# Two chained graph networks on one core: the last groups of the second network interleaved after the loop, and a GpSimd sum and a VectorE mask moved inside it

### What does this kernel compute?

```python
def layernorm(x, gamma, beta):
    mu = jnp.mean(x, axis=-1, keepdims=True); var = jnp.var(x, axis=-1, keepdims=True)
    return (x - mu) * jax.lax.rsqrt(var + EPS) * gamma + beta
# first network: three layers
mask = adjacency_matrix.astype(jnp.float32) + jnp.eye(n, dtype=jnp.float32) > 0
for l in range(attn_w.shape[0]):
    si = x @ attn_w[l, :d]
    sj = x @ attn_w[l, d:]
    scores = si[:, :, None] + sj[:, None, :] + attn_b[l]
    scores = jnp.where(scores >= 0, scores, 0.2 * scores)
    attn = jax.nn.softmax(jnp.where(mask, scores, -jnp.inf), axis=-1)
    h = layernorm(x + jnp.einsum('bij,bjd->bid', attn, x), g1[l], beta1[l])
    ff = jax.nn.gelu(h @ W1[l] + b1[l], approximate=False) @ W2[l] + b2[l]
    x = layernorm(h + ff, g2[l], beta2[l])
# second network: one layer of attention
h = jnp.einsum('bnf,of->bno', graph_input, W)
e = jax.nn.leaky_relu(h @ a1 + jnp.swapaxes(h @ a2, 1, 2), negative_slope=ALPHA)
attn = jax.nn.softmax(jnp.where(adj == 0, NEG_INF, e), axis=2)
h_prime = jax.nn.elu(jnp.einsum('bnm,bmf->bnf', attn, graph_input))
# around them
h = jnp.maximum(_layernorm(x), 0.0); x = x + first_network(h, adj)
h = jnp.maximum(_layernorm(x), 0.0); return x + second_network(h, adj)
```

### Which lines change?

The extra windows go: the loop ends with window 95 (`walk`). What is left follows in a written-out order on each engine, in which the steps of the last four groups (0 to 3 of the last turn) alternate. Each of them has its own masks, scores, probabilities and outputs (`late_...`), in buffers that are free by then, and two score banks, two banks for the turned probabilities and two pairs of banks for the sums take turns. The late additions into x1 of slots 2 and 3, the product of stage 95 with its gain, and the output additions of groups 2 and 3 are on VectorE; the output additions of groups 0 and 1 stay on GpSimd.

In the loop, GpSimd's sum into x1 moves from the end of a window to the next one, behind `kcol` and, where a new group's mask is made in that window, behind that mask. The mask moves to step 0, right behind the score dots and ahead of the second network's maxima and of the first `glo`. GpSimd's product with `rows[:, l, 2]` moves ahead of the small operations for a new group's first norm.

```diff
...
     assert L == 3 and MF == 8 and ITERS >= 4
-    LAST = 3 * GROUPS + LAG1 + 2
+    END = ITERS - 1
+    LATE = PER - 1
...
             for k in range(PER):
                 window(it, k)
-        for k in range(LAST + 1 - (ITERS - 1) * PER):
-            window(ITERS - 1, k)
+        for k in range(PER):
+            window(END, k)
+    def at_end(it, k):
+        return isinstance(it, int) and it == END and k == LATE
...
+        late_e = [le1, e1, half(xs[3], 0), e1]
+        late_pt = [lpts, pts, half(xs[3], 1), pts]
+        late_mask = [mask1, mask0[0], mask0[1], mask0[2]]
+        late_adj = [adj1, adjin, adj1,
+                    hth[0][:].rearrange("p c t -> p (c t)").bitcast(I32).rearrange("p (b j) -> p b j", j=P)]
+        late_max = [lnmax, nmax, lnmax, nmax]
+        late_sum = [lrsum, rsum, lrsum, rsum]
+        late_inv = [lrinv, kcol, lrinv, kcol]
+        late_ob = [ob[0], ob[1], wide(ghi, 0), wide(ghi, 1)]
+        late_ea = [ea, xs[0], wide(glo, 0), wide(glo, 1)]
+        score_bank = [psT, psH[1], psT, psH[1]]
+        turn_bank = [psG[0], psH[2], psG[0], psH[2]]
+        sum_banks = [(psH[0], psG[1]), psY, (psH[0], psG[1]), psY]
         stage_w = [g[:].rearrange("p a b -> p (a b)").bitcast(F32) for g in (ghi, glo)]
...
+            def late_scores(q):
+                pe.wait_ge(l_cols, group(END, q, 2, 1))
+                pe.wait_ge(mask1_ok, group(END, q, 1, 1))
+                if q >= 2:
+                    pe.wait_ge(l_max, group(END, q - 2, 1, 1))
+                score_rows(late_cols[q], late_mask[q], l_sj, score_bank[q])
...
+            def late_sums(q):
+                pe.wait_ge(l_pt_ok, group(END, q, 1, 1))
+                if q in (0, 2):
+                    pe.wait_ge(l_low, group(END, max(q - 2, -1), 2, 2))
+                    pe.wait_ge(l_high, group(END, max(q - 2, -1), 2, 2))
+                if q == 1:
+                    pe.wait_ge(r_ok, stage(END, LATE, 2, 2))
+                if q == 3:
+                    pe.wait_ge(l_low, group(END, 1, 2, 2))
+                    pe.wait_ge(l_high, group(END, 1, 2, 2))
+                for b in range(GB):
+                    last = pe.matmul(sum_banks[q][b // 2][:, b % 2 * D:(b % 2 + 1) * D], late_pt[q][:, b, :],
+                                     late_hl[q][:, b, :], start=True, stop=True)
+                    if b % 2:
+                        last.then_inc(l_agg, 1)
...
             walk(pe, window)
+            ffn2(END, LATE, MF - LAG2)
+            late_scores(0)
+            for c in range(MF - LAG2 + 1, MF):
+                ffn2(END, LATE, c)
+            late_scores(1)
+            late_turn(0)
+            late_sums(0)
+            late_scores(2)
+            late_turn(1)
+            late_sums(1)
+            late_turn(2)
+            late_scores(3)
+            late_sums(2)
+            late_turn(3)
+            late_sums(3)
...
+            def late_norm(q):
+                act.wait_ge(l_small, group(END, q, 4, 4))
+                norm(late_hl[q], x1[q], late_ln[q], ACT.Relu).then_inc(l_relu, 1)
+            def late_kink(q):
+                act.wait_ge(l_sj, group(END, q, 1, 1))
+                act.wait_ge(l_cols, group(END, q, 2, 2))
+                kink(late_rl[q], late_cols[q][:, GB:2 * GB], score_bank[q]).then_inc(l_kink, 1)
...
+            def late_high(q):
+                for h in range(2):
+                    act.wait_ge(l_low, group(END, q, 2, h + 1))
+                    if h == 0 and q < 2:
+                        act.wait_ge(out_st[q], END * (16 * SLOTS // 2))
+                    for b in (2 * h, 2 * h + 1):
+                        last = act.activation(late_ob[q][:, b, :], sum_banks[q][h][:, b % 2 * D:(b % 2 + 1) * D],
+                                              ACT.Relu, scale=late_inv[q][:, b:b + 1])
+                    last.then_inc(l_high, 1)
+                act.activation(late_ea[q][:], late_ea[q][:], ACT.Exp).then_inc(l_ea, 1)
...
             walk(act, window)
+            late_norm(1)
+            late_kink(0)
+            late_exps(0)
+            late_norm(2)
+            late_copy(0)
+            late_kink(1)
+            act.wait_ge(ln2_small, stage(END, LATE, 4, 4))
+            norm(rr, rr, ln2, ACT.Identity).then_inc(n2_ok, 1)
+            late_exps(1)
+            late_copy(1)
+            late_kink(2)
+            late_norm(3)
+            late_exps(2)
+            late_high(0)
+            late_copy(2)
+            late_kink(3)
+            late_exps(3)
+            late_high(1)
+            late_copy(3)
+            late_high(2)
+            late_high(3)
...
@@ -788,14 +936,14 @@
                     if step == 0 and has(it, k + 2):
                         score_half(it, k + 2, 0, q - (phase <= 1))
                         score_half(it, k + 2, 1, q - (phase <= 1))
-                    if step == 0 and l1 and phase == 2:
-                        dve.wait_ge(l_kink, group(it, q, 1, 1))
-                        scores_and_max(lrl, lv, lnmax).then_inc(l_max, 1)
-                    if step == 1 and has(it, k + 2) and layer(k + 2) == 0:
+                    if step == 0 and has(it, k + 2) and layer(k + 2) == 0:
                         g = (k + 2) // PER * SLOTS + (k + 2) % PER
                         dve.wait_ge(adj_in, group(it, g, 16, 16))
                         dve.tensor_tensor(mask0[g % SLOTS][:], adjin[:], neg_eye[:].rearrange("p (a j) -> p a j", a=1)
                                           .broadcast_to((P, GB, P)), ALU.is_le).then_inc(mask0_ok, 1)
+                    if step == 0 and l1 and phase == 2:
+                        dve.wait_ge(l_kink, group(it, q, 1, 1))
+                        scores_and_max(lrl, lv, lnmax).then_inc(l_max, 1)
                     if step == 1 and has(it, k + 1):
                         for b in range(GB):
...
@@ -849,6 +997,8 @@
                         stats(xin, st0, 0, GB).then_inc(p_stats, 1)
                         dve.wait_ge(p_stats, group(it, g, 2, 1))
                         mean_var(st0, mv0).then_inc(p_stats, 1)
+                    if step == 5 and at_end(it, k):
...
+            def late_stats(q):
+                dve.wait_ge(x_ok, stage(END, 2 * SLOTS + q, 2, 2))
+                stats(x1[q], late_st[q], 0, GB).then_inc(l_stats, 1)
+                dve.wait_ge(l_stats, group(END, q, 2, 1))
+                mean_var(late_st[q], late_mv[q]).then_inc(l_stats, 1)
...
+            def late_dots(q, h):
+                if h == 0:
+                    dve.wait_ge(l_relu, group(END, q, 1, 1))
+                    dve.wait_ge(l_cols, group(END, q - 1, 2, 2))
+                spare = (late_rl, late_v)[h][q][:].rearrange("p b j -> p (b j)").bitcast(BF16)
+                dot_scores(late_hl[q], (uu[:, 1, :], uu[:, 0, :]), h, late_cols[q],
+                           spare.rearrange("p (b d) -> p b d", d=D)).then_inc(l_cols, 1)
...
+            def late_low(q):
+                dve.wait_ge(l_probs, group(END, q, 1, 1))
+                if q >= 2:
+                    dve.wait_ge(l_high, group(END, q - 2, 2, 2))
+                dve.reciprocal(late_inv[q][:], late_sum[q][:]).then_inc(l_recip, 1)
+                dve.wait_ge(l_recip, group(END, q, 1, 1))
+                if q == 0:
+                    dve.wait_ge(l_out, group(END, -1, 2, 2))
+                for h in range(2):
+                    dve.wait_ge(l_agg, group(END, q, 2, h + 1))
+                    for b in (2 * h, 2 * h + 1):
+                        last = dve.tensor_scalar(late_ea[q][:, b, :], sum_banks[q][h][:, b % 2 * D:(b % 2 + 1) * D],
+                                                 late_inv[q][:, b:b + 1], 0.0, ALU.mult, ALU.min)
+                    last.then_inc(l_low, 1)
+            def late_add(s):
+                dve.wait_ge(x_ok, stage(END, 2 * SLOTS + s, 2, 1))
+                dve.wait_ge(x1_ok, group(END, s, 1, 1))
+                dve.tensor_tensor(x1[s][:], x1[s][:], rr[:], ALU.add).then_inc(x_ok, 1)
+            def late_result(q):
+                dve.wait_ge(l_high, group(END, q, 2, 2))
+                dve.tensor_tensor(late_ob[q][:], late_ob[q][:], x1[q][:], ALU.add).then_inc(late_out, 1)
+                dve.wait_ge(l_ea, group(END, q, 1, 1))
+                dve.wait_ge(late_out, 2 * (q - 2) + 1)
+                dve.tensor_tensor(late_ob[q][:], late_ob[q][:], late_ea[q][:], ALU.add).then_inc(late_out, 1)
             dve.wait_ge(eyes, 2)
             dve.wait_ge(made, 6)
...
             walk(dve, window)
+            late_masks(1, adj_in, group(END, 4, 16, 16))
+            late_add(2)
+            late_stats(2)
+            late_dots(1, 0)
+            late_maxima(0)
+            residual(END, LATE)
+            residual_stats(END, LATE)
+            late_dots(1, 1)
+            late_masks(2, adj1_in, group(END, 1, 16, 16))
+            late_masks(3, x_in, group(END, 4, 16, 16))
+            late_dots(2, 0)
+            late_maxima(1)
+            dve.wait_ge(n2_ok, stage(END, LATE, 1, 1))
```

(155 more changed lines are left out.)

### What did one profiled run look like?

How to read it: one execution, slowest core, us unless ns; L and a number is a source line. 1 busy time by engine, 2 the same in 40 slices (tenths; PEclk the granted TensorE clock), 3 DMA queues, 4 the chain that set the end, 5 groups by cost and what they waited for, 6 DMA issues and landing times.

```text
span 2608.4 us, 48209 instructions
## 1 busy us (share of the span) xinstructions
PE 2417.1 (93%) x16007; PEld 1706.0 (65%) x16104; DVE 2100.3 (81%) x7192; ACT 2030.3 (78%) x4202; POOL 1689.3 (65%) x1617
## 2 busy tenths in 40 slices
PE   2799999999999999999999999999999999999972
PEld 2476766776677766777667766777667776677651
DVE  3777898788987888788887889878888889888753
ACT  2577778888878878888878888788888888788763
POOL 2356676666766677666766677676766667666762
PEclk9999999999999999999999999999999999999985
DMA  5111221122211222112311222211321122111211
GB/s 173 36 25 25 61 62 32 31 54 69 58 25 38 49 70 57 33 38 57 74 33 37 42 69 63 32 37 42 77 53 38 32 59 78 33 38 33 58 29 40
DMA packets 299273, 129.89 MB, mean 50 GB/s; under 512 B 210960, under 2 KB 297744, under 8 KB 299024
## 3 DMA queue, kind: packets, MB, share of 16 engines
q1 hardware_dynamic: 299024, 126.81, 20.5%
HBM read 59.66 MB, written 16.78 MB: 29 GB/s over the span
## 4 chain that ended last, share of the span: by engine, by line
PE 74%; DVE 11%; ACT 7%; POOL 4%; issue 2%; SPq 1%; DMA 1%; another core or an unknown queue 0%; POOLq 0%; DVEq 0%; ACTq 0%
PE psY L473 31%; PE psH L459 28%; DVE nhl L699 5%; PE psG L438 4%; PE psG L459 4%; PE psT L425 2%; PE psT L432 2%; DVE glo L715 1%; PE psT L533 1%; ACT rr L573 1%; ACT ghi L595 1%; PE psG L533 1%; ACT psH L595 1%; DVE pts L862 1%; PE psH L409 1%
## 5 line engine op out<-in xcount | busy, mean ns | idle before, releaser
L473 PE MATMUL psY<-w2h,ghi 128*128 128x256 f16 x3072 | 838.7, 273 | 7.1 <-DVE rr L725 4.2
L473 PE MATMUL psY<-w2l,ghi 128*128 128x256 f16 x3072 | 838.4, 273 | 0.0
L473 PE MATMUL psY<-w2h,glo 128*128 128x256 f16 x3072 | 838.2, 273 | 0.0
L595 ACT ACTIVATE ghi<-psH,b1col 128x512 f16<-128x512 f32 x672 | 464.9, 692 | 320.8 <-PE psH L459 309.4
L715 DVE TENSOR_TENSOR glo<-psH,ghi 128x512 f16<-128x512 f32 x672 | 457.7, 682 | 244.4 <-ACT psH L595 244.2
L459 PE MATMUL psH<-hth,w1h 128*128 128x512 f16 x1344 | 511.9, 381 | 9.8 <-DMA htl<-nhl 5.8
L459 PE MATMUL psH<-hth,w1l 128*128 128x512 f16 x1344 | 512.1, 381 | 0.0
L459 PE MATMUL psH<-htl,w1h 128*128 128x512 f16 x1344 | 512.0, 381 | 0.0
L595 ACT ACTIVATE psH<-psH,b1col 128x512 f32<-128x512 f32 x672 | 446.2, 664 | 0.0
L473 PEld LDWEIGHTS psY<-w2h,ghi 128*128 128x128 f16 x3072 | 301.1, 98 | 102.9 <-DVE glo L715 7.8
L473 PEld LDWEIGHTS psY<-w2l,ghi 128*128 128x128 f16 x3072 | 301.0, 98 | 95.5 <-issue 1.1
(11 more groups left out here) (107 smaller groups left out, 4880.6 us busy)
## 6 DMA issues: line engine op xcount, KB each, us to landing
xin<-in_x_dram SPq DMA_DIRECT2D x32, 512.0 KB, 3.7
x<-in_x_dram SPq DMA_DIRECT2D x32, 512.0 KB, 4.7
out_dram<-ob SPq DMA_DIRECT2D x32, 512.0 KB, 2.9
adjin<-in_adj_dram SPq DMA_DIRECT2D x32, 256.0 KB, 3.9
adj<-in_adj_dram SPq DMA_DIRECT2D x32, 256.0 KB, 3.1
glo<-in_L_gnn_W_dram SPq DMA_DIRECT2D x3, 1024.0 KB, 4.9
ghi<-in_L_gnn_W_dram SPq DMA_DIRECT2D x3, 1024.0 KB, 5.1
hth<-nhl SPq DMA_TRANSPOSE x96, 3.2
```

The source lines that it names most:

```text
L473: last = pe.matmul(psY[b // 2][:, b % 2 * D:(b % 2 + 1) * D], g[:, c, b * P:(b + 1) * P], w[:, l, c, :], start=(c == 0 and n == 0 and b % ...
L595: last = act.activation(dst, bank[:], ACT.Gelu, bias=b1col[:, layer(k), m:m + 1], scale=1.0 / WSCALE)
```

### How long did it take before?

| | |
|---|---|
| time, median of 3 runs | 2606.74 us (2606.63 to 2608.85) |
| the profiled execution: its time, its span | 2610.49 us, 2608.4 us |
| busy, share of the span | PE 93%, PEld 65%, DVE 81%, ACT 78%, POOL 65% |
| 300 to 2300 us (2000 us): busy | PE 1941.92, DVE 1702.13, ACT 1644.76, POOL 1372.04 us |
| 2552.0 to 2574.3 us (22.3 us): busy | PE 6.02, DVE 9.77, ACT 8.09, POOL 6.45 us |
| granted TensorE clock, share of full speed | 0.99 from 300 to 2300 us, 0.50 from 2552.0 to 2574.3 us |

### Did it help?

Faster: a run takes 3.9% less time than it did.

| | before | after |
|---|---|---|
| median, us | 2607.76 (2606.63 to 2608.85) | 2505.44 (2504.73 to 2506.16) |
| ratio to before | | 0.9608, 95% interval 0.9591 to 0.9624 |
| profiled execution: span, us | 2608.4 | 2503.7 |
| from the first feed-forward product to the last, us | 2422.0 | 2361.9 |
| TensorE busy in that stretch, us | 2361.05 | 2347.48 |

The kernel is 102 us faster.

The account below looks back on a forecast made before the run. The prediction took TensorE to bound the loop and one chain of second-network groups, no engine, to bound the end: 2607 - 44 (end) - 35 (loop) = 2528 us, range 2510 to 2558.

Parts of the forecast that it names:

- The end of the kernel: Behind the last hidden product: the late groups, 22.3 us apart, overlap and share engines; 44 us less, counted 42 to 45.
- The loop: In the loop, bounded by TensorE: moving sum and mask readies the mask about 1.8 us earlier; 35 us less.
- the term for TensorE's waits: In loop windows with a new group's mask, TensorE waits 43.7 us for score rows; 35 us of it goes.
- The way to slower: Moved sum and mask delay maxima and norms over 2 us in 32 windows, groups serialise: near 2620 us, chance 0.04.

### Why was the prediction wrong?

The prediction gave 2528 us, 2510 to 2558; the kernel took 2505.4 us. The direction and both places of the gain were right; one of the two terms, the loop's, was too small.

The 102 us have two causes. Behind the loop the last four groups overlap, which brings 44 us. In the loop GpSimd's operations no longer hold VectorE's score dots (128x256 products with a row sum, from which the attention scores are made), which brings 58.5 us. With the new end alone and the loop as before the kernel took 2563.9 us.

**The end of the kernel: 44 us predicted, 44 measured.** The step was: four groups of the second network follow one another 22.3 us apart on idle engines; overlapped, the last one starts where stage 95's norm lets it, and the time falls by 44 us. From the last feed-forward product to the end it fell from 88.6 to 44.4 us, and with the new end alone the kernel took 2563.9 us against 2608.3. That the number came out this close is partly luck, as two of its parts were off by 3 us and cancelled: the last group's statistics came 14 us behind the last product, where some 11 were counted (2531 against 2520), and from there the group took 30 us instead of 33.

**The loop: 35 us predicted, 58.5 measured.** This is the step that failed: the term for TensorE's waits was sized too small, and a second term, TensorE's longer busy time, was put at nothing. In the profiled executions the loop lost 60.1 us, 46.5 of idle time and 13.6 of busy time.

The delay was read at the mildest window. The prediction took one held dot of 1.74 us and reckoned that the mask would come 1.8 us earlier, against waits of 1.6 us on average, and so credited 35 of 43.7 us of waiting. That dot was from the window with the shortest hold of the turn. In the three other windows with a new group's mask two dots in a row were held, the first by GpSimd's product, the second by its sum: 1.58 and 2.57 us in window 10, where a free dot takes 0.42. The holds came to 3.3, 3.75, 3.0 and 1.3 us in the four windows of a turn, against waits of TensorE of about 2.9, 1.3, 1.9 and 0.3 us. With all holds gone, all 44.5 us of waits at the score rows went, not four fifths of them.

A cost beyond the wait was left out. For the same number of matmuls TensorE was busy 13.6 us less after the change. Before it, behind a wait of 2.88 us, products of 512 columns took 0.63 us instead of 0.38, and the granted clock was 0.52 from 1258 to 1260 us: the lower of its two levels, 1.2 instead of 2.4 GHz. The Trainium skill, "TensorE: Matmul & The Clock Gate", section "What's actually happening", has these two levels and lets recent activity choose between them. The traces agree as far as they go: of six waits of that length in the loop four were followed by a stretch at half clock, and two were not. When the wait of one window in each turn was filled with extra matmuls, the low clock behind it went, and the kernel before became 3.9 us faster with more work. So the clock is part of the 13.6 us, some 7 us as an estimate: TensorE was busy 18.5 us at half clock in the loop before and 3.8 us after, and half of the difference is lost, as at that clock a product came every 0.43 us instead of every 0.215. The rest stays open. With only the sum put back TensorE was busy 8.3 us longer than with the whole change, at full clock throughout the loop, so the clock is not all of it.

**The main cause of the loop's gain** is that GpSimd's two operations of 2.35 us, its product and its sum into x1, no longer hold VectorE's score dots, behind which the mask comes and, behind the mask, TensorE's score rows. Two of the three moves do it, and each nearly by itself: with the sum's move alone the kernel took 2520.9 us, with the product's move ahead of the small operations alone 2524.0, with both 2505.8 and with neither 2563.9 (always with the new end and the mask in its old place). The prediction named the sum and the mask, and left out the product's move. The mask, to which it gave a share, brought nothing beside the other two (2505.4 us with its move, 2505.8 without) and some 4 us beside the product's move alone: 2518.9 against 2524.0 us, on two chips that differ by 1 us, where the intervals of the two ratios overlap. The mask's move by itself was not tried.

**The way to slower**, that the moved sum would hold up the second network's maxima and the norms, did not show: with the sum's move alone the loop gained 43 us. It did hold one dot of the second network in a turn, 0.94 us instead of 0.42; with the product's move beside it the dot was held as long and the kernel took 2505.8 us.

### What carries over to other kernels?

- When GpSimd runs beside VectorE, list the long VectorE instances of one form with what GpSimd did at that moment, and do it for every kind of window, not for one: the median dot was 0.42 us, and nearly the whole loss lay in two dots each of three windows of a turn and one of the fourth, up to 2.57 us long.
- A short reordering on an engine with spare time can bring as much as moving the costly operation: GpSimd's small operations, put behind its product, let product and sum start some 2 us earlier against VectorE's dots in three windows of a turn and brought 40 us over eight turns.
- A wait of the engine that bounds the loop can cost more than its length; look at the durations of the products behind it before crediting only the idle time. Here the busy time gave 13.6 us beside 46.5 us of idle time.

### What did the runs show of the hardware?

VectorE and GpSimd hold each other: a dot that reads two SBUF tensors ended only behind the GpSimd operation beside it (2.57 us instead of 0.42), while that operation hardly grew (2.42 us instead of 2.35). The reverse shows too: beside a VectorE operation of 128x1024 with two SBUF inputs (1.23 us), GpSimd's multiplication of four columns took 1.04 us instead of 0.20. The Trainium skill, "GPSIMD Engine Reference", section "8. Key points", says that GpSimd shares its SBUF interfaces with VectorE and contends with instructions that have two SBUF inputs or run in a two-port mode. The traces agree for instructions with two SBUF inputs. A mask with one SBUF input was held as well; in which mode it runs no row says. Timeline of after, at the end: this mask, held by GpSimd's product, and the same form later without one beside it:

```profile
2455.22 2.36 POOL L1231 TENSOR_TENSOR rr<-rr,rows 128x1024 f32<-128x1024 f32 x1
...
2455.90 1.96 DVE L1039 TENSOR_SCALAR mask<-adjin 128x512 bf16<-128x512 int32 x1
...
2467.48 0.42 DVE L1039 TENSOR_SCALAR mask<-adj 128x512 bf16<-128x512 int32 x1
```

An instruction with one input from PSUM and one from SBUF went on undisturbed, 0.29 us beside a GpSimd addition:

```profile
2485.41 2.36 POOL L1255 TENSOR_TENSOR ob<-ob,ea 128x1024 f32<-128x1024 f32 x1
2485.47 0.29 DVE L855 CUSTOM_DVE_ANT_0 rb<-psH,rb 128x128 f32<-128x128 f32 x1 [0.95 <-ACT rb L678]
```
